# Turning x and y with VectorE instead of TensorE, and weighting whole token tiles, in a fused metaformer layer

## The chip, the cores and the metric

One core of one Trainium2 chip runs the whole program. The metric is device time in microseconds (us) of one execution. Three runs of the kernel before gave 2231.0 to 2235.13 us, with a median of 2234.68. Engines are named as in the profile: PE is TensorE, DVE is VectorE, ACT is ScalarE, POOL is GpSimd, SP is SyncE; PEld is PE's loading of weights.

## The reference, cut to what matters

The input is x of shape (4, 128, 128, 128), float32: four images, 128 channels, 128 by 128 pixels. A pixel is a token. Layer by layer:

```python
x  = x + conv_ref(ln_c(x))                 # conv_ref: the block below, on the image and on its transpose, summed
#   t = ln(t, ln0); t = t + (sigmoid(y1) * y1) @ W_out.T          y1 = ln(t, ln1)
#   wht = ln(t, ln2) @ W_whiten.T;  k = square(relu(wht @ W_key.T))
#   t = t + sigmoid(wht @ W_recep.T) * (k @ W_value.T)
t  = to_tokens(x)                          # (4, 16384, 128)
p  = softmax(ln_t(t) @ router_w + router_b); top_p, top_i = top_k(p, 2); top_p /= sum(top_p)
t  = t + sum over the two chosen experts of top_p * (ln_t(t) @ expert_w[e] + expert_b[e])    # 8 experts
x  = from_tokens(t)
```

Every operation works on one token alone, so the block on the transposed image gives the same values as on the image, and the kernel computes it once and doubles it.

## The kernel before, in words

The 65536 tokens are cut into 128 groups of 512 tokens, each of 4 tiles of 128 tokens. Input and output lie by channel (128 channels on the partitions, 512 tokens in a row), while the statistics and gates are taken by token (128 tokens on the partitions, 128 channels in a row). So each group is turned from channels to tokens at the start (x) and back at the end (y), and z1, z2 and z3 are turned from tokens to channels in between, always on PE against an identity, four 128x128 pieces at a time (`turn`, L374).

The work is a software pipeline. Each engine has a `step(s, q)` that does the parts of several groups: group s+1 or s+2 is turned, group s is normalised, s-1 goes through the attention matrix, s-2 through the key matrix (`split_product`, three float32r matmuls of 512 columns for each product), s-3 through the value matrix, s-4 through router and experts, s-5 to s-7 through the sums over the experts and to the output. The first 9 steps and the last ones are written out; 116 steps in between run in a loop of 4 steps a turn. The order on each engine is the order of its code; engines wait for each other by semaphores.

All 8 experts are computed for each token. The products of one tile with four experts fill one PSUM bank (a chunk); a group has 8 chunks, and they go round four banks (`expert_ring`). DVE multiplies seven chunks by their gates (L828), each 128x512 elements, and ACT one chunk in four pieces (L590). The 8 weighted parts of a group, 2 MB, are then summed by accumulating DMAs that POOL issues: halves (4 onto 4, 1024 KB, L852), quarters (2 onto 2, 512 KB, L852), the last pair (256 KB, L852) and x1 onto the sum (256 KB, L856). A further 256 KB DMA adds x to t1 (L856, `carried_ready`). Ahead of these DMAs a one-column instruction (`paced`, L865, L877) takes the waits. POOL also raises variances to the power -1/2 (L888, L898). SP loads x (L314) and stores y (L326).

The names that the change and the prediction touch: `x_tok` is x by token, `att` the bank with the attention product that DVE adds to t0 to make `t1` (L785), `gates` the eight weights of a token, `weighted` the weighted expert parts, `var_eps` the variances for POOL, `shift` the negative mean times rstd, which ACT uses to normalise (L522).

Of the kernel before, what the change touches and what calls it, by code (L numbers as in the profile page):

```python
# [31 lines left out]
P = 128  # L32
TILES = 4
TOKENS = TILES * P
# [15 lines left out]
Y_TURN = 3  # L50

Z3_TURN, Z2_TURN = 0, 1

TANH_BLOCK = 2

SCALAR_CHUNK = 1


def metaformer_layer(
# [27 lines left out]
    CHUNKS = 2 * TILES  # L87
    assert C == P and H * W % TOKENS == 0 and HALF * P == TOKENS and HB == 4 and E == 8
# [9 lines left out]
    with ExitStack() as ctx:  # L98
# [9 lines left out]
        bank = [ctx.enter_context(nc.psum_tensor(f"bank{i}", [P, TOKENS], F32)) for i in range(8)]  # L108
        turn_a, turn_b, value, att = bank[0], bank[1], bank[2], bank[7]
        hidden = [bank[3], bank[4], bank[5], bank[6]]  # L110
        expert_means, rout_means = (bank[2], bank[6]), bank[7][:, 0:router_w.shape[1]]
        expert_ring = [bank[2], bank[7], bank[5], bank[6]]

        def tiled(t):
# [58 lines left out]
        logit_parts = sb("logit_parts", [P, TILES, 2 * E])  # L173
# [10 lines left out]
        paced = sb("paced", [P, 2, UNROLL])  # L184
# [16 lines left out]
        x_turned, z1_turned, z2_turned, z3_turned = (sem(n) for n in ("x_turned", "z1_turned", "z2_turned", "z3_turned"))  # L201
        att_done, recep_done, value_done, router_done, y_turned = (
            sem(n) for n in ("att_done", "recep_done", "value_done", "router_done", "y_turned"))
# [12 lines left out]
        bn_ready, var_eps_ready = sem("bn_ready"), sem("var_eps_ready")  # L216
        centred_ready, t0_ready, t1_ready, z2_lo_ready = (
            sem(n) for n in ("centred_ready", "t0_ready", "t1_ready", "z2_lo_ready"))
        gated_kv_ready, x1_ready, z3_lo_ready = (sem(n) for n in ("gated_kv_ready", "x1_ready", "z3_lo_ready"))
        logit_parts_ready, logits_ready = sem("logit_parts_ready"), sem("logits_ready")  # L220
# [40 lines left out]
        def wait_weighted(eng, g, c):  # L261

            if c == SCALAR_CHUNK:
                eng.wait_ge(weighted_scalar_ready, count(g))
            else:
                eng.wait_ge(weighted_ready, count(g - 1, CHUNKS - 1, c + (c < SCALAR_CHUNK)))

        def statistics_rows(s):

            rows = [row for row, g in ((X, s + 1), (T0, s), (T1, s - 1), (X1, s - 3)) if live(g)]  # L270
            return (rows[0], rows[-1] + 1) if rows else None
# [18 lines left out]
        def _(sp):  # L290
            def load(dst, source, loaded):
                sp.dma_start(dst, source).then_inc(loaded, 16)


            load(ident[:], identity, ident_loaded)
            load(x_in[:, 0, :], x_groups[:, 0, 0, :], x_loaded[0])
# [3 lines left out]
            load(x_in[:, 1, :], x_groups[:, 0, 1, :], x_loaded[1])  # L300
# [11 lines left out]
            def load_x(g, k):  # L312
# [633 lines left out]
```

## Time and profile before

| | |
|---|---|
| median of 3 runs | 2234.68 us |
| profiled execution, its own time | 2234.89 us |
| its span, first to last instruction | 2233.1 us |
| busy: PE, DVE, ACT, POOL | 98%, 87%, 81%, 48% |
| granted PE clock, mean | 0.990 |
| HBM read and written | 35.0 MB, 33.6 MB |

The profile's page gives busy time by engine, a chain of work that ended last, the costliest groups of instructions and the DMA queues. A busy PE is not PE at its peak, since its matmuls overlap: the start of one matmul to the start of the next is what one costs, and the duration printed beside it is longer.

### The profile page before, as it was taken

How to read it: one execution, taken by the hardware profiler on the slowest of the kernel's cores; microseconds unless marked ns; L12 is line 12 of the kernel's file. 1: busy time of each engine (PE TensorE's matmuls, PEld its weight loads, DVE VectorE, ACT ScalarE, POOL GpSimd, SP SyncE). 2: the span in 40 equal slices, each digit the busy share in tenths (PEclk: the TensorE clock that was granted, in tenths of full speed). 3: DMA queues.
4: the chain of work that ended last, by engine and by line, in shares of the span. 5: the costliest groups of instructions: out<-in, count | busy, mean ns of one | idle time of the engine just before them, and what ended most of it. 6: DMA issues, size and time to landing. Idle time of an engine off the chain costs nothing.

```text
span 2233.1 us, 49687 instructions
## 1 busy us (share of the span) xinstructions
PE 2189.1 (98%) x14420; PEld 1958.0 (88%) x14420; DVE 1946.3 (87%) x6682; ACT 1809.3 (81%) x4098; POOL 1077.9 (48%) x1426
## 2 busy tenths in 40 slices
PE   5999999999999999999999999999999999999998
PEld 3888898898898898898898898898898889889887
DVE  4788998998998998998998998998899899899875
ACT  3778888888888888888888888888888888888874
POOL 2344544554554554554554554554554454454443
PEclk8999999999999999999999999999999999999999
DMA  2387888788788788788888888888888888878876
GB/s 68 70 164 156 168 176 173 165 177 174 164 176 174 164 176 175 164 175 173 167 173 176 164 174 175 167 171 178 168 169 176 171 168 177 172 166 175 171 142 138
DMA packets 131207, 366.82 MB, mean 164 GB/s; under 512 B 15075, under 2 KB 17379, under 8 KB 115044
## 3 DMA queue, kind: packets, MB, share of 16 engines
q0 software_dynamic: 91008, 297.84, 71.5%
q1 hardware_dynamic: 40164, 68.58, 8.2%
q8 instruction: 15, 0.25, 0.0%
q14 instruction: 20, 0.16, 0.0%
HBM read 35.01 MB, written 33.55 MB: 31 GB/s over the span
## 4 chain that ended last, share of the span: by engine, by line
PE 97%; DVE 1%; ACT 1%; issue 1%; POOL 0%; DMA 0%; SPq 0%; ACTq 0%; POOLq 0%
PE bank L406 20%; PE bank L340 16%; PE bank L342 16%; PE bank L341 16%; PE bank L374 13%; PE bank L469 5%; PE bank L477 5%; PE bank L431 2%; PE bank L430 2%; ACT z L522 0%; PE bank L381 0%; POOL rstd L898 0%; DVE bn L678 0%; DMA wout<-in_w_out_t 0%; PE bank L350 0%
## 5 line engine op out<-in xcount | busy, mean ns | idle before, releaser
L828 DVE TENSOR_TENSOR weighted<-bank,gates 128x512 f32<-128x512 f32 x896 | 594.2, 688 | 33.9 <-PE bank L342 9.8
L406 PE MATMUL bank<-wvalue,squared 128*128 128x128 f32 x4096 | 523.4, 276 | 0.1
L406 PEld LDWEIGHTS bank<-wvalue,squared 128*128 128x128 f32 x4096 | 491.2, 193 | 0.7 <-ACT squared L569 0.4
L888 POOL TENSOR_TENSOR rstd<-var_eps,minus_half 128x4 f32<-128x4 f32 x128 | 132.2, 1033 | 727.4 <-DVE var_eps L697 727.4
L522 ACT ACTIVATE z<-t,shift,rstd 128x128 f32<-128x128 f32 x1024 | 431.9, 483 | 17.3 <-POOL shift L901 12.6
L340 PE MATMUL bank<-exp_hi,z_hi 128*128 128x512 f32 x1024 | 427.9, 418 | 1.1 <-DVE weighted L828 1.1
L852 POOL DMA_DIRECT2D weighted<-weighted x378 | 413.6, 1094 | 4.0 <-DMA weighted<-weighted 2.2
L342 PE MATMUL bank<-exp_hi,z_lo 128*128 128x512 f32 x1024 | 405.1, 396 | 0.0
L341 PE MATMUL bank<-exp_lo,z_hi 128*128 128x512 f32 x1024 | 403.6, 394 | 0.0
L564 ACT ACTIVATE relu<-bank 128x512 f32<-128x512 f32 x512 | 304.4, 595 | 19.2 <-PE bank L342 5.5
L569 ACT ACTIVATE squared<-relu 128x512 f32<-128x512 f32 x512 | 308.3, 631 | 0.0
L898 POOL TENSOR_TENSOR rstd<-var_eps,minus_half 128x12 f32<-128x12 f32 (+1 forms) x129 | 290.4, 2251 | 29.0 <-DVE var_eps L697 22.5
L374 PE MATMUL bank<-ident,z 128*128 128x128 f32 x1536 | 241.1, 280 | 18.2 <-ACT z L522 18.2
L590 ACT ACTIVATE weighted<-bank,gates 128x128 f32<-128x128 f32 x512 | 146.0, 368 | 116.9 <-DVE gates L815 116.9
L342 PEld LDWEIGHTS bank<-exp_hi,z_lo 128*128 128x128 f32 x1024 | 193.5, 189 | 47.1
L340 PEld LDWEIGHTS bank<-exp_hi,z_hi 128*128 128x128 f32 x1024 | 193.4, 189 | 36.6 <-DVE weighted L828 2.1
L341 PEld LDWEIGHTS bank<-exp_lo,z_hi 128*128 128x128 f32 x1024 | 193.9, 189 | 35.0
L785 DVE TENSOR_TENSOR t<-bank,t 128x512 f32<-128x512 f32 x128 | 88.5, 691 | 151.6 <-PE bank L469 151.6
L340 PE MATMUL bank<-z_hi,mix_hi 128*128 128x512 f32 x512 | 215.7, 421 | 0.0
L522 ACT ACTIVATE z<-x,shift,rstd 128x128 f32<-128x128 f32 x512 | 210.0, 484 | 1.6 <-POOL shift L890 1.6
L341 PE MATMUL bank<-z_lo,mix_hi 128*128 128x512 f32 x512 | 205.3, 401 | 0.0
L342 PE MATMUL bank<-z_hi,mix_lo 128*128 128x512 f32 x512 | 204.9, 400 | 0.0
(103 smaller groups left out, 4131.3 us busy)
## 6 DMA issues: line engine op xcount, KB each, us to landing
weighted<-weighted POOLq DMA_DIRECT2D x126, 1024.0 KB, 9.5
weighted<-weighted POOLq DMA_DIRECT2D x126, 512.0 KB, 5.1
x_in<-in_x SPq DMA_DIRECT2D x128, 256.0 KB, 4.0
t<-x_tok POOLq DMA_DIRECT2D x128, 256.0 KB, 7.5
out<-y_out SPq DMA_DIRECT2D x128, 256.0 KB, 2.0
weighted<-weighted POOLq DMA_DIRECT2D x126, 256.0 KB, 8.3
weighted<-x POOLq DMA_DIRECT2D x126, 256.0 KB, 5.2
raw_exp<-in_expert_w SPq DMA_DIRECT2D x1, 512.0 KB
```

Of the source, the lines that this page charges most:

```text
L340: pe.matmul(dst, lhs_hi, rhs_hi, start=True, stop=False)
L341: pe.matmul(dst, lhs_hi, rhs_lo, start=False, stop=False)
L342: return pe.matmul(dst, lhs_lo, rhs_hi, start=False, stop=True)
L374: last = pe.transpose(dst[:, i * P:(i + 1) * P], src_tile(i), ident[:])
L406: last = pe.matmul(value[:, t * C:(t + 1) * C], squared[:, j, t * P:(t + 1) * P], wvalue[:, j, :], start=(j == 0), stop=(j == HB - 1))
L522: last = act.activation(dst[:, t, :], src[:, t, :], ACT.Identity, bias=shift[:, row, t:t + 1], scale=rstd[:, row, t:t + 1])
L564: act.activation(relu[:, j, :], hidden[j][:], ACT.Relu).then_inc(relu_ready, 1)
L569: act.activation(squared[:, j - 1, :], relu[:, j - 1, :], ACT.Square).then_inc(squared_ready, 1)
L590: last = act.activation(weighted[:, q, h * HALF + e, t * C:(t + 1) * C], expert_ring[SCALAR_CHUNK % 4][:, one], ACT.Copy, scale=gates[:, t ...
L828: dve.tensor_tensor(weighted[:, q, h * HALF:(h + 1) * HALF, t * C:(t + 1) * C], tiled(expert_ring[c % 4]), gates[:, t, h * HALF:(h + 1) * ...
L852: pool.dma_start(weighted[:, slot, 0:n].rearrange("p e t -> p (e t)"), weighted[:, slot, n:2 * n].rearrange("p e t -> p (e t)"), accum_op= ...
L898: pool.tensor_tensor(rstd[:, lo:hi], var_eps[:, lo:hi], minus_half[:, 0:hi - lo], ALU.pow).then_inc(rstd_t_ready, 1)
```

## The change

x and y are no longer turned on PE. DVE turns them with its transpose of 32 by 32 blocks (`turn_x` and the transpose at the end of `step`). Since that transposes blocks only, the loads and stores place the blocks: each x load and each y store is four DMAs of 32 partitions, with pieces of 128 tokens (512 bytes) in place of 512 tokens (2048 bytes). PE loses the x turn at the start of a step and the y turn among the experts, and ACT loses the two copies from PSUM that went with them. The last two groups are still turned by PE, which sums them as it turns.

The experts of a tile fill a pair of neighbouring banks, and three pairs go round. DVE weights a tile with one instruction of 128x1024 elements: tiles 0, 2 and 3; ACT takes tile 1 in eight pieces. z1 and z3 are turned into the bank that x and y used. The statistics of x1 are handed to POOL apart from the others. On DVE the centring of the next group moves to the end of a step; on POOL the DMA that adds x1 moves from the next step's start to just ahead of the rstd of the other rows. A copy of the logits is dropped: one reduction adds their two parts.

```diff
 # SP
-                wait_for(sp, x_turned, g - 2)
-                sp.dma_start(x_in[:, k, :], x_groups[:, g // PER_IMAGE, g % PER_IMAGE, :]).then_inc(x_loaded[k], 16)
+                wait_for(sp, x_tok_ready, g - 2)
+                for i in range(QUADS):
+                    sp.dma_start(quad(x_in[:, k, :], i), quad_of(x_groups, g, i)).then_inc(x_loaded[k], 16)
...
 # PE
-                    pe.wait_ge(x_loaded[1 - k], load_count(g, 1 - k))
-                    wait_first(pe, (y_ready, s - 8, 1, 0), (x_tok_ready, s, 1, 0))
-                    turn(turn_b, lambda t: x_in[:, 1 - k, t * P:(t + 1) * P], x_turned)
...
-                        wait_weighted(pe, s - 5, 4)
+                        wait_weighted(pe, s - 5, 2)
...
+                        elif c >= 2 * PAIRS:
+                            wait_weighted(pe, g, t - PAIRS)
...
-                            wait_for(pe, y_sum_ready, g, 16)
-                            wait_first(pe, (x_tok_ready, s + 1, 1, 0), (y_ready, place - 1, 1, 0))
-                            slot = g % UNROLL if isinstance(g, int) else (q - 7) % UNROLL
-                            turn(turn_b, lambda t: weighted[:, slot, 0, t * P:(t + 1) * P], y_turned)
...
 # ACT
-                    act.activation(y_out[:, 1 - k, :], turn_b[:], ACT.Copy).then_inc(y_ready, 1)
...
-                act.activation(x_tok[:, (q + 2) % UNROLL], tiled(turn_b), ACT.Copy).then_inc(x_tok_ready, 1)
...
+                    act.wait_ge(experts_done, count(g - 1, CHUNKS, 2 * t + 2))
+                    for e in range(E):
+                        last = act.activation(weighted[:, q, e, t * C:(t + 1) * C], expert_pairs[t % PAIRS][:, e * C:(e + 1) * C], ACT.Copy,
+                                              scale=gates[:, t, e:e + 1])
...
 # DVE
+            def turn_x(g, q, k):
+                dve.wait_ge(x_loaded[k], load_count(g, k))
+                wait_for(dve, carried_ready, g - UNROLL, 16)
+                dve.transpose(x_tok[:, q].rearrange("p t (j r) -> p t j r", r=BLOCK), block_order(x_in[:, k, :])).then_inc(x_tok_ready, 1)
...
+                def weigh(t):
+                    dve.wait_ge(experts_done, count(s - 5, CHUNKS, 2 * t + 2))
+                    dve.tensor_tensor(weighted[:, q, :, t * C:(t + 1) * C], expert_pairs[t % PAIRS].rearrange("p (e c) -> p e c", e=E),
+                                      gates[:, t, :].unsqueeze(2).to_broadcast([P, E, C]), ALU.mult).then_inc(weighted_ready, 1)
...
+                    wait_for(dve, y_sum_ready, g, 16)
+                    if live(place - 2):
+                        dve.wait_ge(y_stored[1 - k], load_count(place - 2, 1 - k))
+                    dve.transpose(block_order(y_out[:, 1 - k, :]), weighted[:, slot, 0].rearrange("p (t j r) -> p t j r", t=TILES, r=BLOCK)
+                                  ).then_inc(y_ready, 1)
+
+                if live(s - 4):
+                    dve.wait_ge(gates_ready, count(s - 4))
+                    weigh(0)
+                if live(s + 2):
+                    turn_x(s + 2, (q + 2) % UNROLL, k)
+                    dve.wait_ge(x_tok_ready, count(s + 2))
+                    pair_statistics(x_tok[:, (q + 2) % UNROLL], X)
+                if live(s - 4):
+                    weigh(2)
+                    weigh(3)
+                if live(s + 1):
+                    make_centred(s + 1, (q + 1) % UNROLL)
...
 # POOL
+                if live(s - 6) and not direct(s - 6):
+                    wait_for(pool, experts_added, s - 6, 16)
+                    wait_for(pool, y_sum_ready, s - 7, 16)
+                    pool.tensor_tensor(paced[:, 2, q:q + 1], minus_half[:, 0, 0:1], minus_half[:, 0, 0:1], ALU.add)
+                    slot = (q - 6) % UNROLL
+                    add_tokens(weighted[:, slot, 0], x1[:, slot].rearrange("p t c -> p (t c)"), y_sum_ready)
```

The order on three engines, in a steady step. First DVE before, from the attention sum (t<-bank,t) to the weighting of the experts:

```order
L785 TENSOR_TENSOR t<-bank,t 128x512 [waits att_done]
L678 BN_STATS bn<-x 128x6
L678 BN_STATS bn<-t 128x6 [waits t1_ready]
L678 BN_STATS bn<-t 128x6
L799 TENSOR_TENSOR one_hot<-expert_ids,top_id 128x4x8 [waits top_id_ready]
...
L696 TENSOR_SCALAR neg_mean<-bn 128x16 [waits bn_ready]
L697 SCALAR_TENSOR_TENSOR var_eps<-bn,eps_rows 128x16
L806 TENSOR_SCALAR top_prob<-gap_tanh 128x4 [waits gap_tanh_ready]
...
L811 TENSOR_TENSOR one_hot<-one_hot,top_prob 128x64 [waits one_hot_ready,top_prob_ready]
L815 TENSOR_TENSOR gates<-one_hot 128x32 [waits one_hot_weighted]
L828 TENSOR_TENSOR weighted<-bank,gates 128x4x128 [waits experts_done,y_turned,gates_ready]
L828 TENSOR_TENSOR weighted<-bank,gates 128x4x128 [waits experts_done] x6
```

And DVE in the change, from the same sum to the same place (psum is what was bank):

```order
L818 TENSOR_TENSOR t<-psum,t 128x512 [waits att_done]
L822 TENSOR_TENSOR one_hot<-one_hot,top_prob 128x64 [waits one_hot_ready,top_prob_ready]
L700 BN_STATS bn<-t 128x6 [waits t1_ready]
...
L832 TENSOR_TENSOR gates<-one_hot 128x32 [waits one_hot_weighted]
L709 TENSOR_SCALAR neg_mean<-bn 128x12 [waits shift_t_ready,bn_ready]
...
L851 STREAM_TRANSPOSE y_out<-weighted 128x4x4x32 [waits y_stored1,y_sum_ready]
...
L841 TENSOR_TENSOR weighted<-psum,gates 128x8x128 [waits experts_done]
...
L716 STREAM_TRANSPOSE x_tok<-x_in 128x512 [waits carried_ready]
...
L700 BN_STATS bn<-x_tok 128x6 [waits x_tok_ready]
...
L841 TENSOR_TENSOR weighted<-psum,gates 128x8x128 [waits experts_done]
...
L841 TENSOR_TENSOR weighted<-psum,gates 128x8x128 [waits experts_done]
```

The one-hots, the top probabilities and x1's statistics left the stretch behind the attention sum; both turns and x's statistics came into it, ahead of the second and third weighting.

PE before, where a step ends with the last expert chunk and the next begins:

```order
L340 MATMUL bank<-exp_hi,z_hi 128x512 [waits weighted_ready]
L341 MATMUL bank<-exp_lo,z_hi 128x512
L342 MATMUL bank<-exp_hi,z_lo 128x512
...
L374 MATMUL bank<-ident,x_in 128x128 [waits y_ready,x_loaded0]
L374 MATMUL bank<-ident,x_in 128x128 x3
...
L406 MATMUL bank<-wvalue,squared 128x128 [waits weighted_ready]
L406 MATMUL bank<-wvalue,squared 128x128 x3
L374 MATMUL bank<-ident,z 128x128 [waits relu_ready,z3_ready]
```

PE in the change at the same place:

```order
L376 MATMUL psum<-exp_hi,z_hi 128x512 [waits weighted_ready]
L377 MATMUL psum<-exp_lo,z_hi 128x512
L378 MATMUL psum<-exp_hi,z_lo 128x512
...
L435 MATMUL psum<-wvalue,squared 128x128 [waits weighted_ready]
L435 MATMUL psum<-wvalue,squared 128x128 x3
L410 MATMUL psum<-ident,z 128x128 [waits silu_ready,z3_ready]
```

The x turn is gone, and the value matmuls follow the last chunk at once; their wait is now for the weighting of tile 2 of the same step, since the value bank belongs to that tile's pair.

POOL before, a whole step from the weighted group to the quarters (128x2048 are the halves, 128x1024 the quarters):

```order
L865 TENSOR_TENSOR paced<-minus_half 128x1 [waits experts_added,weighted_ready]
L856 DMA weighted<-x 128x512
L852 DMA weighted<-weighted 128x2048
L877 TENSOR_TENSOR paced<-minus_half 128x1 [waits quarters_added,z2_ready]
L856 DMA t<-x_tok 128x512
L852 DMA weighted<-weighted 128x512
...
L888 TENSOR_TENSOR rstd<-var_eps,minus_half 128x4 [waits z3_ready,var_eps_ready]
L890 TENSOR_TENSOR shift<-neg_mean,rstd 128x4 [waits rstd_x1_ready]
...
L898 TENSOR_TENSOR rstd<-var_eps,minus_half 128x12 [waits z2_ready,t0_ready,z1_ready,halves_added]
L901 TENSOR_TENSOR shift<-neg_mean,rstd 128x8 [waits rstd_t_ready]
L852 DMA weighted<-weighted 128x1024
```

And in the change:

```order
L896 TENSOR_TENSOR paced<-minus_half 128x1 [waits weighted_ready]
L887 DMA weighted<-weighted 128x2048
...
L908 TENSOR_TENSOR paced<-minus_half 128x1 [waits quarters_added,x_tok_ready]
L891 DMA t<-x_tok 128x512
L887 DMA weighted<-weighted 128x512
L918 TENSOR_TENSOR rstd<-var_eps,minus_half 128x4 [waits z3_ready,var_x1_ready]
L920 TENSOR_TENSOR shift<-neg_mean,rstd 128x4 [waits rstd_x1_ready]
L924 TENSOR_TENSOR paced<-minus_half 128x1 [waits y_sum_ready,experts_added]
L891 DMA weighted<-x 128x512
...
L937 TENSOR_TENSOR rstd<-var_eps,minus_half 128x12 [waits z2_ready,t0_ready,z1_ready,halves_added]
L940 TENSOR_TENSOR shift<-neg_mean,rstd 128x8 [waits rstd_t_ready]
L887 DMA weighted<-weighted 128x1024
```

The wait for the last pair's sum (experts_added) moved from the next step's first instruction to a place between that sum's own issue and the rstd of the same step.

## Rows read from the trace of the kernel before

**Rows 1.** The page: busy time by engine, and the chain that ended last.

```profile
PE 2189.1 (98%) x14420; PEld 1958.0 (88%) x14420; DVE 1946.3 (87%) x6682; ACT 1809.3 (81%) x4098; POOL 1077.9 (48%) x1426
...
PE 97%; DVE 1%; ACT 1%; issue 1%; POOL 0%; DMA 0%; SPq 0%; ACTq 0%; POOLq 0%
```

**Rows 2.** Timeline, PE, two step starts; start, duration, instruction, count.

```profile
1100.28 1.06 PE L406 MATMUL bank<-wvalue,squared 128*128 128x128 f32 x8
...
1116.65 0.60 PE L374 MATMUL bank<-ident,x_in 128*128 128x128 f32 x4
1117.09 1.06 PE L406 MATMUL bank<-wvalue,squared 128*128 128x128 f32 x8
```

**Rows 3.** Timeline, DVE, two early steps that have no y turn yet.

```profile
112.93 0.69 DVE L785 TENSOR_TENSOR t<-bank,t 128x512 f32<-128x512 f32 x1 [1.05 <-PE bank L469]
...
129.39 0.69 DVE L785 TENSOR_TENSOR t<-bank,t 128x512 f32<-128x512 f32 x1 [1.04 <-PE bank L469]
```

**Rows 4.** Timeline, DVE, a steady step; in brackets the idle time ahead.

```profile
1109.93 0.69 DVE L785 TENSOR_TENSOR t<-bank,t 128x512 f32<-128x512 f32 x1 [1.04 <-PE bank L469]
1110.54 0.43 DVE L678 BATCH_NORM_STATS2 bn<-x 128x6 f32<-128x256 f32 x1
1110.88 0.76 DVE L678 BATCH_NORM_STATS2 bn<-t 128x6 f32<-128x256 f32 x2
1111.56 0.27 DVE L799 TENSOR_TENSOR one_hot<-expert_ids,top_id 128x32 f32<-128x32 f32 x2
1111.76 0.16 DVE L696 TENSOR_SCALAR neg_mean<-bn 128x16 f32<-128x16 f32 x1
...
1111.92 0.16 DVE L806 TENSOR_SCALAR top_prob<-gap_tanh 128x4 f32<-128x4 f32 x1
...
1112.89 4.65 DVE L828 TENSOR_TENSOR weighted<-bank,gates 128x512 f32<-128x512 f32 x7 [0.24 <-PE bank L342]
...
1126.74 0.69 DVE L785 TENSOR_TENSOR t<-bank,t 128x512 f32<-128x512 f32 x1 [1.04 <-PE bank L469]
```

**Rows 5.** Groups by line and shape: count | busy us, mean ns | idle before.

```profile
L828 DVE TENSOR_TENSOR weighted<-bank,gates 128x512 f32<-128x512 f32 x896 | 594.2, 688 | 33.9 <-PE bank L342 9.8
...
L590 ACT ACTIVATE weighted<-bank,gates 128x128 f32<-128x128 f32 x512 | 146.0, 368 | 116.9 <-DVE gates L815 116.9
...
L767 DVE TENSOR_TENSOR x<-gated_kv,t 128x512 f32<-128x512 f32 x128 | 85.9, 671 | 0.0
...
L617 ACT ACTIVATE x_tok<-bank 128x512 f32<-128x512 f32 x126 | 75.2, 597 | 57.4 <-PE bank L374 57.0
...
L671 DVE TENSOR_TENSOR exp_lo<-full_exp,exp_hi 128x1024 fp32r<-128x1024 f32 x1 | 1.2, 1224 | 0.0
...
L655 DVE CAST mix_hi<-full 128x512 fp32r<-128x512 f32 x1 | 0.4, 427 | 0.0
```

**Rows 6.** Timeline, POOL, the same stretch: two quarter issues and what lies between.

```profile
1099.12 0.91 POOL L852 DMA_DIRECT2D weighted<-weighted  x1
...
1104.31 0.19 POOL L877 TENSOR_TENSOR paced<-minus_half 128x1 f32<-128x1 f32 x1 [1.17 <-DMA weighted<-weighted]
...
1105.02 1.19 POOL L852 DMA_DIRECT2D weighted<-weighted  x1
...
1113.58 2.27 POOL L898 TENSOR_TENSOR rstd<-var_eps,minus_half 128x12 f32<-128x12 f32 x1
...
1116.07 0.91 POOL L852 DMA_DIRECT2D weighted<-weighted  x1
```

**Rows 7.** The page: DMA queues (packets, MB, share of 16 engines), one issue's time to landing.

```profile
q0 software_dynamic: 91008, 297.84, 71.5%
q1 hardware_dynamic: 40164, 68.58, 8.2%
...
weighted<-weighted POOLq DMA_DIRECT2D x126, 256.0 KB, 8.3
```

**Rows 8.** Timeline, SP's queue, a load at the start.

```profile
1.18 0.43 SPq L292 DMA_DIRECT2D x_in<-in_x  x1
```

More of the change, by code:

```diff
@@ L87, in metaformer_layer @@
     CHUNKS = 2 * TILES
+    VECTOR_TILES = [t for t in range(TILES) if t != SCALAR_TILE]
+    VECTORS = TILES - 1
+    QUADS = P // BLOCK
     assert C == P and H * W % TOKENS == 0 and HALF * P == TOKENS and HB == 4 and E == 8
@@ L259, in wait_first, with wait_weighted, quad, quad_of @@
                     return
-        def wait_weighted(eng, g, c):
-            if c == SCALAR_CHUNK:
+        def wait_weighted(eng, g, t):
+            if t == SCALAR_TILE:
                 eng.wait_ge(weighted_scalar_ready, count(g))
             else:
-                eng.wait_ge(weighted_ready, count(g - 1, CHUNKS - 1, c + (c < SCALAR_CHUNK)))
+                eng.wait_ge(weighted_ready, count(g - 1, VECTORS, VECTOR_TILES.index(t) + 1))
+        def quad(t, i):
+            return t[i * BLOCK:(i + 1) * BLOCK, :].rearrange("r (j n) -> r j n", j=QUADS)
+        def quad_of(groups, g, i):
+            image = groups[:, g // PER_IMAGE, g % PER_IMAGE, :]
+            return image[:, i * P:(i + 1) * P].rearrange("(j r) n -> r j n", r=BLOCK)
+        def block_order(t):
+            return t.rearrange("p (j t a) -> p t j a", j=QUADS, t=TILES)
+        def lasts(place):
+            return sum(direct(y_group(i)) for i in range(place + 1))
+        def y_count(place):
+            return place + 1 - lasts(place) if isinstance(place, int) else count(place)
         def statistics_rows(s):
-            rows = [row for row, g in ((X, s + 1), (T0, s), (T1, s - 1), (X1, s - 3)) if live(g)]
+            rows = [row for row, g in ((X, s + 1), (T0, s), (T1, s - 1)) if live(g)]
             return (rows[0], rows[-1] + 1) if rows else None
@@ L700, in prepare_first, with make_centred @@
+            def make_centred(g, q):
+                dve.wait_ge(rstd_t_ready, count(g))
+                for t in range(TILES):
+                    last = dve.scalar_tensor_tensor(centred[:, t, :], x_tok[:, q, t, :], neg_mean[:, X, t:t + 1], g0_row[:],
+                                                    ALU.add, ALU.mult)
+                last.then_inc(centred_ready, 1)
             def prepare_first():
+                turn_x(0, 0, 0)
                 prepare_rows()
-                wait_for(dve, x_tok_ready, 0)
+                dve.wait_ge(x_tok_ready, 1)
@@ L775, in step @@
                 if live(s - 3):
-                    dve.wait_ge(x1_ready, count(s - 3))
-                    pair_statistics(x1[:, (q - 3) % UNROLL], X1, range(1))
+                    dve.wait_ge(bn_x1_ready, count(s - 3))
+                    wait_for(dve, shift_x1_ready, s - 4)
+                    moments_to_rows(slice(X1, X1 + 1), var_x1_ready)
                 if live(s - 4):
@@ L780, in step @@
                     dve.tensor_copy(top_id[:], top_index[:, :, 0:2]).then_inc(top_id_ready, 1)
+                    wait_for(dve, gap_tanh_ready, s - 4)
+                    dve.tensor_scalar(top_prob[:, :, 0], gap_tanh[:], -0.5, 0.5, ALU.mult, ALU.add)
+                    dve.tensor_scalar(top_prob[:, :, 1], gap_tanh[:], 0.5, 0.5, ALU.mult, ALU.add).then_inc(top_prob_ready, 1)
+                    dve.wait_ge(top_id_ready, count(s - 4))
+                    for j in range(2):
+                        last = dve.tensor_tensor(one_hot[:, :, j, :], expert_ids[:, 0:1, :].to_broadcast([P, TILES, E]),
+                                                 top_id[:, :, j:j + 1].to_broadcast([P, TILES, E]), ALU.is_equal)
+                    last.then_inc(one_hot_ready, 1)
                 if live(s - 1):
```

307 lines of the change are left out of this document (141 added, 166 removed).

## The prediction

> **What bounds the kernel now.** I read the page first. PE is busy for 98% of the span and the chain that ended last runs over PE for 97% of it [rows 1]: the reader is to see that no other engine sets the end. Then the timeline of PE over one steady step. The value matmuls start at 1100.28 and again at 1117.09, so a step takes 16.81 us [rows 2], and with the overlap of matmuls taken into account there is no gap in it. DVE's timeline shows the same step from the other side: the attention sum comes at 1109.93 and 1126.74, again 16.81 us, and each time DVE has waited 1.04 us for PE [rows 4]. Averages hide that DVE is nearly as full: 1946.3 us over 128 groups are 15.2 us a step, ACT's 1809.3 are 14.1 [rows 1]. So PE can give back less than a microsecond a step before another engine, or a ring of waits over several, takes over. The question is what the change does to those rings.
>
> **What PE loses.** The x turn stands at 1116.65 and the value matmuls behind it at 1117.09: 0.44 us [rows 2]. The early steps that have no y turn yet lie 129.39 - 112.93 = 16.46 us apart [rows 3], so the y turn is worth 16.81 - 16.46 = 0.35. PE's own work is then 16.81 - 0.79 = 16.02 us a step.
>
> **What DVE and ACT pay.** Seven weightings at 688 ns go, 4.82 us. Three of twice the size come. The row with 128x1024 float32 operands on DVE took 1224 ns [rows 5]; that is what I take, 3.67 in all, and the other end is twice the small one, 1.38 each. A transpose of blocks is in no row. The nearest is an instruction that reads and writes 128x512 float32 in SBUF, x1's sum at 671 ns, which I take; the fastest instruction of that size took 427 [rows 5], the lower end; the upper end is two passes, 1.34. Sum: -4.82 + 3.67 + 1.34 = +0.19, so DVE has about 15.4 us of work a step, still under 16.02. The logits' copy and the extra pair of x1's statistics are a few short instructions each way, off the rings below; I count them at nothing, within 0.2 us either way. ACT loses two copies of 597 ns and gains four pieces of 368 [rows 5]: +0.28, 14.4 us. That is covered by ACT's idle time; without the cover it would cost its 0.28.
>
> The Trainium skill speaks against the price of the turn. Its page "VectorE: DVE Perf Modes", section "The three transpose paths", gives 311 ns for a VectorE transpose of 128x128 in bf16. As an estimate, four of them for 512 columns would be 1.24 us, and both turns together would cost 1.1 us a step more than in the sum here. No trace so far shows a transpose on DVE, so the measured one will decide.
>
> **The ring over PE and DVE.** A new wait closes it: PE's value matmuls of the next step wait for the weighting of tile 2, whose pair holds the value bank. All of PE's next step is queued behind that wait. From value matmuls to attention sum PE needs 1109.93 - 1100.28 = 9.65 us [rows 2, 4], and none of that changes. From the sum to the first weighting DVE took 1112.89 - 1109.93 = 2.96; of this go the wait of 0.24, the statistics of x1 (1110.88 - 1110.54 = 0.34), the one-hots (1111.76 - 1111.56 = 0.20) and the top probabilities (0.16), which the change puts ahead of the sum [rows 4]. That leaves 2.02. Then come in order the y turn 0.67, weighting of tile 0 1.22, the x turn 0.67, x's statistics 0.68 (as t's, 1111.56 - 1110.88 [rows 4]) and the weighting of tile 2, 1.22. Ring: 9.65 + 2.02 + 0.67 + 1.22 + 0.67 + 0.68 + 1.22 = 16.13 us. With the lower end of 0.43 for a turn it is 15.65, below PE's 16.02; with the upper ends 16.13 + 2 x 0.67 + 2 x 0.16 = 17.79.
>
> **The ring over POOL and its DMA queue.** On POOL the wait for the last pair's sum now stands ahead of the rstd of the same step, and the quarters are issued behind that rstd; the next last pair waits for these quarters. What queues behind the new wait: rstd, shift, the quarters, and through the shift ACT's z2 and PE's turn of z2. Before, quarters were issued at 1099.12, the last pair at 1105.02, and it landed 8.3 us later [rows 6, 7]: 14.20 us from issue to landing. In between the queue also served the sum with x1, 256 KB, which the change moves out of this stretch. At the queue's rate (71.5% of 2233.1 us for 297.84 MB, 5.36 us a MB [rows 7]) that is 1.41, so 12.79 remain. From landing to the next quarters POOL does a paced instruction and a DMA issue (1105.02 - 1104.31 = 0.71) and the rstd and shift (1116.07 - 1113.58 = 2.49) [rows 6]. Ring: 12.79 + 0.71 + 2.49 = 15.99 us. If the x load, half of the hardware queue's 8.2% or 0.7 us a step [rows 7], also leaves the stretch, 15.3; if the sum with x1 was hidden and gives nothing back, 17.4. I take 15.99, since the queue is served in the order of issue.
>
> **The loads and stores in quarters.** Four times the packets with a quarter of the bytes. Their price is between nothing and four times the hardware queue's 8.2% [rows 7]; they lie off every ring as long as they land in time, since x is loaded more than a step ahead, so I take nothing. SP issues six more DMAs ahead of the weights at the start, 0.43 each [rows 8], 2.6 us, against an x turn and a copy of 0.6 us each that leave the first group's path; nothing, with ends of -1.2 and +2.6 us.
>
> **The sum.** Three rings of 16.02, 16.13 and 15.99 us replace one of 16.81. Where three are this near to each other they catch on one another; I add 0.07 and forecast 16.2 us a step. That is 0.61 less in the loop's 116 steps and in three more at its edges, 119 x 0.61 = 72.6 us. The profiled execution's span of 2233.1 becomes 2160.5; its own time was 1.8 us longer than the span, 2234.89, which is the median within 0.2. Predicted: 2162 us.
>
> **Rivals.**
> - PE stays the only bound. For it speaks that DVE's work is 15.4 us and the DVE ring's 16.13 rests on whole durations although neighbours overlap: the attention sum lasts 0.69 and the next starts after 0.61 [rows 4]. Against it: the wait on tile 2. Then 0.79 x 119 = 94 us go: 2141 us, and down to 2130 if the steps at the start and end gain as well.
> - The POOL ring is longer than reckoned. For it speaks its end of 17.4 and that a DMA issue alone took 0.91 [rows 6], where 0.71 stands here for one and the paced instruction together. Against: POOL waits most of the time and the queue has a gap. A ring half a microsecond above 16.13, 16.6, gives 0.21 x 119 = 25 us: 2210 us.
> - The turns cost two passes. A block transpose of four-byte elements at half the rate adds 0.67 twice to the DVE ring: 17.47 us, 0.66 above before, 119 x 0.66 = 79 us: 2314 us, slower. It decides from (16.81 - 16.13) / 2 = 0.34 above the 0.67 on, that is 1.01 us a turn. The estimate from the skill's page above, 1.24, would come out on this side too. Against it: no instruction on DVE of this size took more than 0.69 us in the rows.
> - Small pieces choke the DMA engines. If a 512-byte piece takes as long as one of 2048, the hardware queue needs 32.8%, with the software queue 104% of the span, 18.2 us a step, 165 us more: 2400 us. By the Trainium skill, "DMA: Bandwidth & Descriptors", section "Specifications", 512 bytes is the smallest transfer at full rate, and this case would not arise; no row of this trace times such a piece in the steady steps.
> - The change does not bring what it removes: PE waits for what it saved, a step stays at 16.8, 2235 us.
>
> **How the numbers follow.** The forecast 0.45, PE alone 0.22, the longer POOL ring 0.13, no gain 0.04, two passes 0.12, small pieces 0.04. Faster: 0.45 + 0.22 + 0.13 = 0.80. Within 0.2% (about what a measurement of this kernel can tell from no change): 0.04. Slower: 0.16. A range from 2130 to 2235 us holds the first four cases and leaves out the last two, some 0.16 to 0.2.
>
> **What would show it.** The starts of the value matmuls should lie 16.0 to 16.4 us apart. The transpose on DVE should take 0.6 to 0.8 us and the weighting 1.15 to 1.25. PE should show short waits for DVE ahead of the value matmuls; if the POOL ring decides, PE waits ahead of the turn of z2 for ACT, ACT's z2 for POOL's shift, and POOL's third paced instruction for the DMA. If the turn takes over 1 us, or PE waits over 0.8 us a step, the prediction is wrong; if PE has no waits at all, it is 20 us too high.

## The result, and the profile after

The changed kernel takes 2170.4 us (median of 4 runs, 2168.28 to 2173.21) against 2234.86 (4 runs) for the kernel before on the same chip: a ratio of 0.9722, 95% interval 0.9705 to 0.9739. The prediction was 2162 us. The profiled execution took 2173.21 us, with a span of 2171.4. In the runs beside the experiments the same code of the kernel before took between 2226.03 us, at a mean granted clock of 0.995, and 2235.87, at 0.990, so ratios of two experiments can differ by 0.4% for that alone.

The page, engines, chain and DMA queues, as in [rows 1] and [rows 7]:

```profile
PE 2112.3 (97%) x13404; PEld 1843.4 (85%) x13404; DVE 1947.6 (90%) x6548; ACT 1791.3 (82%) x4356; POOL 1122.1 (52%) x1550
...
PE 55%; POOL 14%; issue 13%; DMA 10%; DVE 4%; ACT 3%; POOLq 1%; SPq 0%; DVEq 0%; ACTq 0%
...
q0 software_dynamic: 91008, 297.84, 73.9%
q1 hardware_dynamic: 149988, 68.63, 12.6%
```

The chain is what to read first. It ran over PE for 97%; now only for 55%, and POOL, DMA and the issue of instructions carry most of the rest. So a wait outside PE ends last. The steady step comes from DVE's attention sums. The 12th and the 124th stand here, first after, then before:

```profile
208.85 0.69 DVE L818 TENSOR_TENSOR t<-psum,t 128x512 f32<-128x512 f32 x1 [0.54 <-PE psum L498]
...
2043.98 0.69 DVE L818 TENSOR_TENSOR t<-psum,t 128x512 f32<-128x512 f32 x1 [0.54 <-PE psum L498]
```

```profile
219.18 0.69 DVE L785 TENSOR_TENSOR t<-bank,t 128x512 f32<-128x512 f32 x1 [1.04 <-PE bank L469]
...
2101.52 0.69 DVE L785 TENSOR_TENSOR t<-bank,t 128x512 f32<-128x512 f32 x1 [1.04 <-PE bank L469]
```

Over 112 steps that is 16.385 us a step after and 16.807 before. The span is 61.7 us shorter: 10.3 up to the 12th sum (219.18 - 208.85), 112 x 0.42 = 47.2 in the loop, and 4.2 at the end.

What stands where the seven weightings, the turns and the copies stood [rows 5]: the groups by line and shape.

```profile
L841 DVE TENSOR_TENSOR weighted<-psum,gates 128x1024 f32<-128x1024 f32 x384 | 465.4, 1212 | 52.3 <-PE psum L378 40.1
...
L851 DVE STREAM_TRANSPOSE y_out<-weighted 128x512 f32<-128x512 f32 x126 | 88.8, 704 | 2.7 <-DMA weighted<-x 2.7
L716 DVE STREAM_TRANSPOSE x_tok<-x_in 128x512 f32<-128x512 f32 x128 | 88.6, 692 | 6.8 <-DMA x_in<-in_x 6.8
...
L637 ACT ACTIVATE weighted<-psum,gates 128x128 f32<-128x128 f32 x1024 | 278.2, 384 | 33.5 <-PE psum L378 33.5
```

POOL's timeline over one ordinary step, as [rows 6]:

```profile
1100.54 0.91 POOL L887 DMA_DIRECT2D weighted<-weighted  x1
...
1106.49 1.19 POOL L887 DMA_DIRECT2D weighted<-weighted  x1
...
1113.23 0.19 POOL L924 TENSOR_TENSOR paced<-minus_half 128x1 f32<-128x1 f32 x1 [2.98 <-DMA weighted<-weighted]
1113.36 0.93 POOL L891 DMA_DIRECT2D weighted<-x  x1
1114.02 2.60 POOL L937 TENSOR_TENSOR rstd<-var_eps,minus_half 128x12 f32<-128x12 f32 x1
1116.69 0.20 POOL L940 TENSOR_TENSOR shift<-neg_mean,rstd 128x8 f32<-128x8 f32 x1
1116.84 0.91 POOL L887 DMA_DIRECT2D weighted<-weighted  x1
```

The quarters are issued 16.30 us apart. Of these 12.69 lie between their issue and the landing of the last pair (the wait in brackets at 1113.23 ends there), and 3.61 on POOL from there to the next quarters. Three steps of four take about 16.3 us, the fourth, in which the loop turns, some 16.7. There POOL needs 0.43 instead of 0.13 us from the paced instruction to the DMA issue behind it, and the turn of z2 on PE waits. The rows of POOL, and that of PE:

```profile
1145.89 0.20 POOL L924 TENSOR_TENSOR paced<-minus_half 128x1 f32<-128x1 f32 x1 [2.92 <-DMA weighted<-weighted]
1146.32 0.93 POOL L891 DMA_DIRECT2D weighted<-x  x1 [0.24 <-issue]
```

```profile
1151.60 0.66 PE L410 MATMUL psum<-ident,z 128*128 128x128 f32 x4 [0.32 <-ACT z L558]
```

The waits (us in total, times, longest) show the same path from DMA to PE (of the 42.9 us, 20.2 are one wait):

```profile
POOL paced L924 <- DMA weighted<-weighted: 371.7, 126, 4.2
...
ACT z L558 <- POOL shift L940: 172.3, 122, 6.6
...
PE psum L410 <- ACT z L558: 42.9, 40, 20.2
PEld psum L435 <- DVE weighted L841: 40.4, 116, 0.4
```

The last line is another wait, the one that closes the ring over PE and DVE. It is there as well, 0.35 us each time. Which of the two sets the step can't be read from the sums; the experiments decide it.

### The profile page after: what moved, and what is told of

Same layout as the page of the kernel before. It is cut to its first block, busy times and chain, and to the rows that moved or that the text cites. A ratio compares the mean times of both kernels' runs of the same rounds, so it can differ in the third digit from the quotient of the medians.

```text
span 2171.4 us, 49211 instructions
## 1 busy us (share of the span) xinstructions
PE 2112.3 (97%) x13404; PEld 1843.4 (85%) x13404; DVE 1947.6 (90%) x6548; ACT 1791.3 (82%) x4356; POOL 1122.1 (52%) x1550
## 3 DMA queue, kind: packets, MB, share of 16 engines
q1 hardware_dynamic: 149988, 68.63, 12.6%
## 4 chain that ended last, share of the span: by engine, by line
PE 55%; POOL 14%; issue 13%; DMA 10%; DVE 4%; ACT 3%; POOLq 1%; SPq 0%; DVEq 0%; ACTq 0%
PE psum L435 14%; DMA weighted<-weighted 10%; PE psum L376 9%; PE psum L377 9%; PE psum L378 9%; POOL rstd L937 7%; PE psum L410 6%; PE psum L498 3%; PE psum L506 3%; ACT z L558 2%; PE psum L463 2%; DVE bn L700 2%; PE psum L462 2%; POOL rstd L918 2%; POOL weighted L891 1%
## 5 line engine op out<-in xcount | busy, mean ns | idle before, releaser
L435 PE MATMUL psum<-wvalue,squared 128*128 128x128 f32 x4096 | 532.5, 278 | 1.1 <-issue 0.6
L435 PEld LDWEIGHTS psum<-wvalue,squared 128*128 128x128 f32 x4096 | 486.9, 192 | 45.9 <-DVE weighted L841 40.4
L841 DVE TENSOR_TENSOR weighted<-psum,gates 128x1024 f32<-128x1024 f32 x384 | 465.4, 1212 | 52.3 <-PE psum L378 40.1
L376 PE MATMUL psum<-exp_hi,z_hi 128*128 128x512 f32 x1024 | 417.2, 407 | 1.0 <-DVE weighted L841 1.0
L377 PE MATMUL psum<-exp_lo,z_hi 128*128 128x512 f32 x1024 | 406.5, 397 | 0.0
L378 PE MATMUL psum<-exp_hi,z_lo 128*128 128x512 f32 x1024 | 404.9, 395 | 0.0
L599 ACT ACTIVATE relu<-psum 128x512 f32<-128x512 f32 x512 | 305.1, 596 | 16.2 <-PE psum L378 2.6
L637 ACT ACTIVATE weighted<-psum,gates 128x128 f32<-128x128 f32 x1024 | 278.2, 384 | 33.5 <-PE psum L378 33.5
L410 PE MATMUL psum<-ident,z 128*128 128x128 f32 x1536 | 245.8, 283 | 46.6 <-ACT z L558 42.9
L378 PEld LDWEIGHTS psum<-exp_hi,z_lo 128*128 128x128 f32 x1024 | 193.3, 189 | 47.2
L376 PE MATMUL psum<-z_hi,mix_hi 128*128 128x512 f32 x512 | 213.7, 417 | 0.0
```

Source lines behind the costliest of these rows:

```text
L376: pe.matmul(dst, lhs_hi, rhs_hi, start=True, stop=False)
L377: pe.matmul(dst, lhs_hi, rhs_lo, start=False, stop=False)
L378: return pe.matmul(dst, lhs_lo, rhs_hi, start=False, stop=True)
L410: last = pe.transpose(dst[:, i * P:(i + 1) * P], src_tile(i), ident[:])
L435: last = pe.matmul(value[:, t * C:(t + 1) * C], squared[:, j, t * P:(t + 1) * P], wvalue[:, j, :], start=(j == 0), stop=(j == HB - 1))
L599: act.activation(relu[:, j, :], hidden[j][:], ACT.Relu).then_inc(relu_ready, 1)
```

## The experiments

The steady step is reckoned as above in every run, from the 12th to the 124th attention sum.

| kernel | median us | ratio to before, interval | steady step us |
|---|---|---|---|
| changed kernel | 2170.4 | 0.9722 [0.9705, 0.9739] | 16.385 |
| e1 rstd first | 2138.85 | 0.9579 [0.9561, 0.9597] | 16.133 |
| e2 y turn early | 2217.77 | 0.9932 [0.9914, 0.9949] | 16.774 |
| e3 both moves | 2139.08 | 0.9579 [0.9561, 0.9597] | 16.133 |
| e4 y turned twice | 2186.17 | 0.9795 [0.9776, 0.9814] | 16.500 |
| e5 whole rows | 2164.56 | 0.9706 [0.9685, 0.9727] | 16.357 |
| e6 before, short turns | 2173.59 | 0.9732 [0.9706, 0.9757] | 16.283 |
| e7 rstd and z3 turn first | 2120.96 | 0.9501 [0.9480, 0.9522] | 15.986 |
| e8 early turn, store held | 2208.58 | 0.9900 [0.9881, 0.9919] | 16.708 |
| e9 early turn, quarter store | 2201.82 | 0.9886 [0.9862, 0.9910] | 16.683 |
| e10 quarter store | 2167.64 | 0.9728 [0.9705, 0.9750] | 16.367 |
| e11 z3 turn first alone | 2170.62 | 0.9738 [0.9715, 0.9761] | 16.392 |
| e12 early turn, no store | 2170.27 | 0.9738 [0.9717, 0.9759] | 16.361 |

**Does the ring over POOL set the step?** (e1) On POOL the wait for the last pair and the sum with x1 go behind the rstd, the shift and the quarters of the same step.

```diff
-                if live(s - 6) and not direct(s - 6):
-                    wait_for(pool, experts_added, s - 6, 16)
 ...                                                # its paced instruction and DMA; rstd L937, shift
                 if live(s - 5) and not direct(s - 5):
                     add_halves((q - 5) % UNROLL, 2, quarters_added)
+
+                if live(s - 6) and not direct(s - 6):
+                    wait_for(pool, experts_added, s - 6, 16)
 ...                                                # its paced instruction
+                    add_tokens(weighted[:, slot, 0], x1[:, slot].rearrange("p t c -> p (t c)"), y_sum_ready)
```

> The changed kernel with one POOL move: the wait for the last pair's sum and the DMA that adds x1 stand behind the rstd, the shift and the quarters of the step, no longer ahead of them. Theory A (the ring over POOL and its DMA queue sets the steady step at 16.39 us): without the ring the step falls to what PE and the PE-DVE ring allow, 16.05 to 16.2, so 2142 to 2154 us against 2170. Theory B (the PE-DVE ring sets it): at most 5 us less, 2165 or more.

Measured: 2138.85 us, 3 us below the range that the first theory gave; the step of 16.13 lies within its 16.05 to 16.2. POOL now waits for DVE's variances, no longer for the last pair, and ACT no longer for the shift. Its waits:

```profile
POOL rstd L918 <- DVE var_eps L710: 433.5, 128, 5.5
POOL rstd L930 <- DVE var_eps L710: 241.3, 129, 17.6
...
PEld psum L435 <- DVE weighted L841: 40.4, 116, 0.3
```

So the ring over POOL did set the step, and cost 0.25 us of it. The wait on the weighting stays. The rstd that stood behind a DMA issue now follows an idle stretch, and is shorter again:

```profile
1109.30 2.27 POOL L930 TENSOR_TENSOR rstd<-var_eps,minus_half 128x12 f32<-128x12 f32 x1 [1.67 <-DVE var_eps L710]
```

**Is the ring over PE and DVE near behind it?** (e2, e3, e4) In e2 the y turn goes ahead of the attention sum, which takes it out of that ring; e3 does this and e1's move; e4 leaves the y turn in place and does it twice, first into a spare tile.

```diff
 # e2, e3: DVE
+                place = s - 7
 ...                                                # its waits
+                    dve.transpose(block_order(y_out[:, 1 - k, :]), weighted[:, slot, 0].rearrange("p (t j r) -> p t j r", t=TILES, r=BLOCK)
+                                  ).then_inc(y_ready, 1)
+
                 if live(s - 1):
                     wait_for(dve, att_done, s - 1)
 ...                                                # attention sum, gates; the y turn goes from its old place, L851
 # e4: DVE
+                    dve.transpose(block_order(spare[:]), weighted[:, slot, 0].rearrange("p (t j r) -> p t j r", t=TILES, r=BLOCK)
+                                  ).then_inc(spare_ready, 1)
                     dve.transpose(block_order(y_out[:, 1 - k, :]), weighted[:, slot, 0].rearrange("p (t j r) -> p t j r", t=TILES, r=BLOCK)
                                   ).then_inc(y_ready, 1)
```

> The changed kernel with one DVE move: the y turn stands ahead of the attention sum, where DVE waits 0.54 us for PE, and no longer between that sum and the weighting of tile 2. This shortens the PE-DVE ring by 0.63 us and leaves the POOL ring alone. Theory A (POOL ring sets the step): no change, 2165 to 2175 us. Theory B (PE-DVE ring sets it): down to PE's own 16.03, 2130 to 2140.

> Both moves of the two kernels beside it. Both theories: both rings are gone and PE's own work of 16.02 to 16.1 us a step is left, 2125 to 2140 us. If a third bound hides behind the two, it stays at 2145 or above.

> The changed kernel with the y turn done twice on DVE, the first time into a spare tile (0.63 us more on DVE, in the PE-DVE ring). Theory A with DVE having room: no change, 2165 to 2175 us. If the PE-DVE ring lies at 16.1 as predicted: 16.7 us a step, 0.35 above now, 2205 to 2215. If the turn were hidden as the price for two passes was not: nothing can be told.

e3 is as fast as e1, so taking the y turn out of the PE-DVE ring brings nothing: that ring was not next. What holds e3 is DVE's weighting of tile 2 (first fence) between two groups of matmuls on PE (second):

```profile
1112.80 1.23 DVE L851 TENSOR_TENSOR weighted<-psum,gates 128x1024 f32<-128x1024 f32 x1 [0.16 <-PE psum L378]
```

```profile
1113.77 0.39 PE L378 MATMUL psum<-exp_hi,z_lo 128*128 128x512 f32 x1
1114.08 1.16 PE L435 MATMUL psum<-wvalue,squared 128*128 128x128 f32 x8
```

DVE starts as soon as PE is done with tile 2 and ends at 1114.03. PE's last matmul of tile 3 starts at 1113.77, and a matmul of that kind puts off the next by 0.23, so the value matmuls could start at 1114.00; they start 0.08 later, and their first weights are not loaded ahead. This is a wait inside PE's own step: it is there although the y turn and the wait for the last pair have left both rings.

e4, at 2186, lies between its two theories. Its timeline gives the ring's length, since with one turn more it does bind (its chain runs over DVE for 23%, over POOL for 2%):

```profile
1100.33 0.70 DVE L854 STREAM_TRANSPOSE spare<-weighted 128x512 f32<-128x512 f32 x1
1100.96 0.67 DVE L856 STREAM_TRANSPOSE y_out<-weighted 128x512 f32<-128x512 f32 x1
...
1115.10 0.69 DVE L819 TENSOR_TENSOR t<-psum,t 128x512 f32<-128x512 f32 x1 [0.55 <-PE psum L499]
...
1116.82 0.71 DVE L854 STREAM_TRANSPOSE spare<-weighted 128x512 f32<-128x512 f32 x1
```

The step there is 16.49 us and the extra turn pushes the next instruction back by 0.63, so without it the ring is 15.86 us. e2 met neither theory. It lost 47 us where none or a gain was expected; the next runs are on that.

**Why does the early y turn lose 47 us?** (e8, e9, e10, e12) A step of e2 is 0.39 us longer than one of the changed kernel. In e2 POOL waits longer for the last pair, and the DMA table shows it landing later (the last column, us from issue to landing); the stores, issued right after the early turn, fall between the issue of the last pair at 1108.59 and its landing at 1115.65. First e2's table, then its timelines of POOL and of SP's queue in that stretch:

```profile
out<-y_out SPq DMA_DIRECT2D x512, 64.0 KB, 2.2
weighted<-weighted POOLq DMA_DIRECT2D x126, 256.0 KB, 7.3
```

```profile
1108.59 1.19 POOL L887 DMA_DIRECT2D weighted<-weighted  x1
...
1115.65 0.19 POOL L924 TENSOR_TENSOR paced<-minus_half 128x1 f32<-128x1 f32 x1 [3.13 <-DMA weighted<-weighted]
```

```profile
1112.50 2.61 SPq L362 DMA_DIRECT2D out<-y_out  x4
```

In the changed kernel the last pair lands in 6.8 us, and the store is issued at 1112.56, only 0.67 us before the landing at 1113.23:

```profile
1112.56 1.86 SPq L362 DMA_DIRECT2D out<-y_out  x4
```

Two theories: the stores hold up the sum of the last pair, or the turn's new place on DVE delays what follows it. e8 holds the store until x is turned.

```diff
 # e8, on e2: SP, ahead of the stores
+                        wait_for(sp, x_tok_ready, s + 2)
 # e9 on e2, e10 on the changed kernel
-                        for i in range(QUADS):
+                        for i in range(1):
                             sp.dma_start(quad_of(out_groups, g, i), quad(y_out[:, 1 - k, :], i)).then_inc(y_stored[1 - k], 16)
 # e12 on e2: SP
-                        sp.wait_ge(y_ready, y_count(place))
-                        for i in range(QUADS):
-                            sp.dma_start(quad_of(out_groups, g, i), quad(y_out[:, 1 - k, :], i)).then_inc(y_stored[1 - k], 16)
```

> The kernel e2 (y turned ahead of the attention sum), with SP holding each y store until x is turned in the same step, 2 us after the time that the store has in the changed kernel. If e2 lost its time because the earlier store ran into the carried sum and the last pair in the POOL ring: back to 2160 to 2180 us. If the turn's place on DVE costs the time: it stays at 2210 to 2220.

> The y turn ahead of the attention sum, as in y_early (2218), but only the first of each group's four stores is issued; the other three quarters of the output are left out. Theory A, the store's bytes lie between the carried sum and the last pair on the DMA engines and hold them up: with a quarter of them the loss goes, steady step 16.3 to 16.5 us, 2160 to 2180. Theory B, the turn's new place on DVE delays what follows it: nothing changes, step 16.7 to 16.8, 2205 to 2220.

> The changed kernel with the same three of four stores left out and the y turn in its place: the base for the run beside it. The stores lie off the ring here: no change but a little less traffic, 2158 to 2172. If it falls by as much as the other one (40 or more), stores hold up the ring in the changed kernel too.

> The y turn ahead of the attention sum, as in y_early (2218, step 16.77), with no store at all of the 126 groups that DVE turns; their output is left out. With a quarter of the store the step was still 16.68 (2202). Theory A, a store in the stretch of the last pair's sum holds it up whatever its size: without one the step goes to 16.4 and the time to 2160 to 2175. Theory B, the turn itself, in its new place, lengthens the ring: step 16.65 to 16.75, 2195 to 2206. Between them (16.5): each has a part.

e8 did not decide it. SP issues in order, so the x loads moved with the stores, into the stretch of the quarters, and an x load took 4.2 us to land where the changed kernel has 2.2 and e2 2.6. The step stayed at 16.71 and the time at 2208.58, just under the range of the second theory. Yet its last pair lands in 6.8 us again, and now the quarters, 512 KB, take longer, 4.9 us where e2 has 4.6 and the changed kernel 4.7:

```profile
weighted<-weighted POOLq DMA_DIRECT2D x126, 512.0 KB, 4.9
x_in<-in_x SPq DMA_DIRECT2D x512, 64.0 KB, 4.2
```

e9 spoke for the turn's place, with 16.68 us although three quarters of the bytes were gone, but it ended below the range of that theory. e12 settled it: the turn stays early, the stores go, and the step is 16.36 us, that of the changed kernel. Nor does the early turn hold DVE up by waiting for the sum that it turns: in e2 it waits once, 2.1 us. The rows of e9 and, below them, the one of e12:

```profile
weighted<-weighted POOLq DMA_DIRECT2D x126, 256.0 KB, 7.1
...
out<-y_out SPq DMA_DIRECT2D x128, 64.0 KB, 3.3
```

```profile
weighted<-weighted POOLq DMA_DIRECT2D x126, 256.0 KB, 6.8
```

So the stores in this stretch are the cause, and the turn's place counts only in that it sets when they are issued. The loss does not go by bytes: a quarter of them (64 KB) costs 16.683 - 16.361 = 0.32 us a step, all four 0.41. Why the first 64 KB cost most of it stays open. In its place in the changed kernel the store costs next to nothing: e10 is 2.8 us below the changed kernel, inside the interval.

**Do the small pieces cost?** (e5) Loads and stores of whole rows again, 2048-byte pieces.

```diff
-                for i in range(QUADS):
-                    sp.dma_start(quad(x_in[:, k, :], i), quad_of(x_groups, g, i)).then_inc(x_loaded[k], 16)
+                sp.dma_start(x_in[:, k, :], x_groups[:, g // PER_IMAGE, g % PER_IMAGE, :]).then_inc(x_loaded[k], 16)
 ...                                                # the stores likewise
```

> The changed kernel with each x load and y store as one DMA of 2048-byte pieces again; the placing of the 32-token blocks is left out, so the channels and tokens of x and y are not where they belong. As the prediction had it (loads and stores lie off every ring): no change, 2165 to 2175 us. If the hardware queue's packets slow the accumulating DMAs, which the POOL ring waits for: its share falls from 12.6% to about 8% and the step by 0.1 to 0.3 us, 2135 to 2158.

2164.56 us, half a microsecond under the range of "no change". The hardware queue's share went from 12.6% to 9.1%, the step from 16.385 to 16.357. The pieces are worth 6 us at most.

**Did PE alone set the step before?** (e6) In the kernel before, looped steps turn one tile of four of x and of y.

```diff
-                    turn(turn_b, lambda t: x_in[:, 1 - k, t * P:(t + 1) * P], x_turned)
+                    turn(turn_b, lambda t: x_in[:, 1 - k, t * P:(t + 1) * P], x_turned, range(TILES if isinstance(s, int) else 1))
 ...                                                # the y turn likewise
```

> The kernel before, where in the looped steps PE turns only the first of the four tiles of x and of y; the other three are left out, all else stays. If PE alone sets its step: three quarters of 0.79 us go, 16.2 us a step, 116 x 0.59 = 69 us less, 2166. If another engine stands close behind PE in the kernel before: less than half of that, 2200 or more.

16.283 us a step where 16.2 was expected: three quarters of 0.79 is 0.59, and 0.52 came. PE did set the step of before, with no other ring between 16.81 and 16.28; in e6 too the chain runs over PE for 97%.

**What binds once POOL is out of the way?** (e7, e11) e1 and e3 stop at the same 16.133 us, each with the wait of PE's loads for tile 2's weighting. e7 puts the turn of z3 ahead of the value matmuls on top of e1, which gives DVE 0.44 us more; e11 does so in the changed kernel alone.

```diff
+                g = s - 4
+                if live(g):
+                    wait_for(pe, z3_ready, g)
+                    wait_for(pe, silu_ready, s - 2)
+                    turn(turn_b, lambda t: z3[:, t, :], z3_turned)
 ...                                                # value matmuls, L435
-                    if t == Z3_TURN and live(g):
 ...                                                # its waits
-                        turn(turn_b, lambda t: z3[:, t, :], z3_turned)
```

> The kernel e1 with PE's turn of z3 (0.44 us) moved ahead of the value matmuls, so that PE has work while tile 2 is being weighted. If what is left over PE's own 16.02 us a step is the wait for that weighting (0.11 us): 16.02 to 16.05, 10 to 13 us less than e1, 2126 to 2129. If it is PE's own work: no change, 2137 to 2141.

> The changed kernel with z3's turn ahead of the value matmuls, and POOL's order as it was. Theory A, POOL and its DMA queue set the step of the changed kernel and PE's wait for tile 2's weighting lies beside it: no change, 2163 to 2174. Theory B, each of the two waits costs its part: 18 us less as on top of the rstd move, 2150 to 2155.

e11 takes the changed kernel's time within 0.2 us: while POOL sets the step, this wait lies beside it. On top of e1 the same edit takes 18 us more, and e7, at 2120.96 us, is faster than either kernel. Busy time in a stretch of 100 us in the loop (PE, PEld, DVE, ACT, POOL, granted clock, DMA share, GB/s), first the changed kernel, then e7:

```profile
1000.00:1100.00 100.00, 98.55 (x629) 86.11 (x629) 91.91 (x308) 84.09 (x206) 53.81 (x73) 1.00 0.90 175
```

```profile
1000.00:1100.00 100.00, 100.00 (x651) 89.40 (x650) 93.67 (x333) 87.10 (x214) 53.29 (x74) 1.00 0.91 181
```

PE has no gap left in e7, and its waits on the weighting and on z2 are gone from the steady steps. Its 15.986 us are PE's own work. That is below the 16.02 to 16.05 that were expected of e7: the wait on the weighting had cost 0.15 us a step and not 0.11.

## Why the prediction was right, point by point

- **PE's own work, 16.02 us a step.** Right: e7 shows 15.99 with PE full. The start from 16.81 minus the two turns held.
- **The turns, 0.67 us each, and the weighting, 1.22.** They took 0.70, 0.69 and 1.21, worked out from the rows of other instructions of that size [rows 5]. The rival of two passes is out by these rows. By the Trainium skill, page "VectorE: DVE Perf Modes", section "The three transpose paths", a VectorE transpose of 128x128 in bf16 takes 311 ns, which gave an estimate of 1.24 for 512 columns. The trace has float32 and 0.70, so the page's figure does not carry over to this form.
- **The ring over PE and DVE, 16.13 us.** Too long by 0.27: e4 gives 15.86. From the attention sum to the first turn DVE takes 1.72 (e4, 1115.10 to 1116.82) where 2.02 was left over from the rows of before. Behind that, whole durations were added, and neighbours overlap: a turn of 0.70 us puts the next instruction off by 0.63. The prediction named this under a rival and took the full durations all the same. Against these, PE's part grew to 9.75 from 9.65 (e4, 1105.35 to 1115.10). This ring, said to be the longest of the three, is the shortest: PE's own work is 15.99, the ring over POOL 16.30.
- **The ring over POOL, 15.99 us.** It is the one that set the step, at 16.30, so the term of the sum that was mis-sized is this one. Its DMA part was right, 12.69 for 12.79: the sum with x1 left the stretch and gave its time back. In e1, which issues that sum right behind the quarters again, the last pair lands in 8.2 us, near the 8.3 of before and not the 6.8 of the change. The POOL part was 3.61 for 3.20. The rstd of 128x12 takes 2.60 us there and 2.27 in [rows 6]; in e1, where no DMA issue stands ahead of it, it takes 2.27 again. It starts at 1114.02 while the DMA issue ahead of it lasts until 1113.36 + 0.93 = 1114.29. All nine traces with this issue ahead have 2.6 us, and all five without it (before, e1, e3, e6, e7) have 2.27; how the 0.33 comes about, no run shows. The duration was taken from a place with another neighbour. The other 0.08 is the paced instruction and the issue, 0.79 to the rstd where 0.71 was taken from another pair. With some 16.7 in the one step of four in which the loop turns, the mean is 16.385.
- **That it was this ring was said as a condition.** "PE waits ahead of the turn of z2 for ACT, ACT's z2 for POOL's shift, and POOL's third paced instruction for the DMA": all three lines stand among the waits after. The rival of the longer POOL ring had the right place and too much of it, 16.6.
- **A wait was missed.** The new wait of the value matmuls for tile 2's weighting was followed back to the attention sum alone. It also goes back to PE's matmuls of tile 2, just ahead, and there it costs 16.133 - 15.986 = 0.15 us a step (e3's rows; e7 against e1). It shows only once POOL is out of the way.
- **The sum.** The loop gave 112 x 0.42 = 47.2 us for 112 x 0.61 = 68.3. All other steps gave 14.5 where 7 x 0.61 = 4.3 were counted. The start, counted at nothing, is a loss: the first attention sum comes at 24.30 where it came at 21.49, a little over the +2.6 set as the upper end (in e5, with whole rows, it comes at 22.73). But the third comes 13.43 us behind the second (first rows below) and did so 16.04 behind before, and the fourth gains more. The granted clock accounts for most of that (second rows: PE's busy time and count, the clock, the DMA share and rate, first of before, then after). From 50 to 80 us and from 160 to 170 the kernel before had a mean clock of 0.77 and 0.66, that is the lower level, 1.2 of 2.4 GHz, for some 20 of the 40 us, and the changed kernel had the full clock. PE was busy for 23.1 and 24.2 of the 30 us, so these rows do not show why it fell. As an estimate from these rows, 20 us at half the clock cost up to 10 us; from the first sum to the 12th the change gains 13.1, of which 11 x 0.42 = 4.6 are the steady steps. The kernel before does not always lose this: its own executions go down to 2226.03 us, at a mean clock of 0.995. So, by this estimate, some 8 of the 64 us gained hang on the clock in the first 170 us. The prediction had no term for it, and no run shows whether the change itself keeps the clock up. This gain and the loop's miss cancel in part; that the time is only 8.4 us from the forecast is luck to that extent.

```profile
47.62 0.69 DVE L818 TENSOR_TENSOR t<-psum,t 128x512 f32<-128x512 f32 x1 [6.30 <-PE psum L498]
...
61.05 0.69 DVE L818 TENSOR_TENSOR t<-psum,t 128x512 f32<-128x512 f32 x1 [1.45 <-PE psum L498]
```

```profile
50.00:80.00 30.00, 23.14 (x130) 0.77 0.13 27
160.00:170.00 10.00, 9.70 (x43) 0.66 0.65 128
```

```profile
50.00:80.00 30.00, 24.15 (x161) 1.00 0.17 37
160.00:170.00 10.00, 9.77 (x70) 1.00 0.79 158
```

- **Loads and stores in quarters, nothing.** Right within 6 us (e5). By the Trainium skill, "DMA: Bandwidth & Descriptors", section "Specifications", 512 bytes is the smallest transfer at full rate. The trace agrees only roughly: the same bytes take 9.1% of the DMA engines' time in 2048-byte pieces and 12.6% in those of 512, which is nearly two fifths more but far from four times as much.

## What to carry to other kernels

When an edit takes work from the engine that binds, reckon each ring of waits that is near with start-to-start times from the trace, not with durations, and take an instruction's time from a place where the same neighbour stands ahead of it. A wait put ahead of short work on a helper engine puts that work into the ring, and moving the work ahead of the wait, as in e1, took 0.25 us off each step, although the DMA waited for then landed in 8.2 us in place of 6.8. Before a gain or a loss in the first steps is put down to a change, compare the granted clock there. A transfer that is hidden where it stands may not be hidden elsewhere: look at what else is served in the stretch into which it moves.

## What the runs showed of the hardware that was not expected

- An instruction on POOL right behind a DMA issue took some 0.3 us longer: rstd 2.60 us behind an issue of 0.93, and 2.27 without one (e1).
- A store of 64 KB on the hardware queue, in the stretch in which a 256 KB accumulating DMA of the software queue is under way, made that land at 7.1 us instead of 6.8 (e9 against e12), and four such stores at 7.3 (e2). The price is mostly in the first one. With x loads and stores in the stretch of the 512 KB quarters, these landed at 4.9 us instead of 4.6 (e8 against e2).
- DVE's transpose of 32 by 32 blocks of 128x512 float32 costs what a sum of that size does, 0.70 us to 0.69.
